# A second norm's factor applied after the feed-forward layers, with the rows transposed unscaled

### What is the reference?

```python
def _encoder_layer(x, ...):
    h = _layernorm(x, ln1_s, ln1_b)
    q = (h @ Wq + bq).reshape(b, t, H, DK)
    k = (h @ Wk + bk).reshape(b, t, H, DK)
    v = (h @ Wv + bv).reshape(b, t, H, DK)
    attn = _linear_attention(q, k, v).reshape(b, t, d)
    x = x + (attn @ Wo + bo)
    h = _layernorm(x, ln2_s, ln2_b)
    h = jax.nn.relu(h @ W1 + b1) @ W2 + b2
    return x + h
```

### What was edited?

For even n, `rstd` no longer writes a factor that `scale` applies. It writes two columns beside the row, the row's standard deviation (power 0.5) and its inverse (power -0.5). The residual's buffer is one column wider on either side for that: constant, 128 numbers, deviation, inverse. TensorE transposes 128 columns that begin at the row's second number and end with the deviation, which now carries the bias in place of the constant 1, so the result of `contract` is the wanted one times the deviation; `move` multiplies by the inverse as it adds, in two instructions of 128 columns (one per tile, each with its factor by row) in place of one of 256. ReLU lets a positive factor through. The row left out of the product is now number 0, not 127, and the folding matrix is changed accordingly. `add_bias` of even n waits for the transposes in place of `scale`. All five engines' lists of stages are in a changed order as well, in the start and in the loop.

```diff
-        b.xe = [sb(f"x{n}{k}", [P, TILES, D + 1]) for k in range(2)]
+        b.xe = [sb(f"x{n}{k}", [P, TILES, XW]) for k in range(2)]      # XW = D + 3
...
     def rstd(b, i, n):
             pool.wait_ge(b.s_squares.sem, b.s_squares.value(i, n))
+            if n % 2 == 0:
+                pool.tensor_tensor(b.xe[i % 2][:, :, X_STD:], b.ms[:, :].unsqueeze(2).to_broadcast([P, TILES, 2]),
+                                   halves[:, :, :], ALU.pow).then_inc(b.s_rstd.sem, 1)
+                return
...
     def add_bias(b, i, n):
-        pool.wait_ge(b.s_normed.sem, b.s_normed.value(i, n))
+        if k == 0:
+            pool.wait_ge(b.s_normed.sem, b.s_normed.value(i, l + 1))
+        else:
+            pool.wait_ge(b.s_tps.sem, b.s_tps.value(i, n))
...
     def move(b, i, n):
-        dve.tensor_tensor(x(b, i), b.ps[:, 0, 0:T].rearrange("p (t f) -> p t f", f=D), x(b, i), ALU.add)\
-            .then_inc(b.s_moved.sem, 1)
+        if n % 2 == 1:
+            dve.tensor_tensor(x(b, i), b.ps[:, 0, 0:T].rearrange("p (t f) -> p t f", f=D), x(b, i), ALU.add)\
+                .then_inc(b.s_moved.sem, 1)
+            return
+        for t in range(TILES):
+            last = dve.scalar_tensor_tensor(x(b, i)[:, t, :], b.ps[:, 0, t * P:(t + 1) * P],
+                                            b.xe[i % 2][:, t, X_RSTD:X_RSTD + 1], x(b, i)[:, t, :],
+                                            ALU.mult, ALU.add)
+        last.then_inc(b.s_moved.sem, 1)
...
     def transposes(b, i, n):
-        norm, src = (n + 1, b.xn) if n < 2 * LAYERS else (LAST, b.z)
-        pe.wait_ge(b.s_normed.sem, b.s_normed.value(i, norm))
+        if n % 2 == 1:
+            src = b.xe[i % 2][:, :, 2:2 + D]
+            pe.wait_ge(b.s_rstd.sem, b.s_rstd.value(i, n + 1))
+        else:
+            src = b.xn if n < 2 * LAYERS else b.z
+            pe.wait_ge(b.s_normed.sem, b.s_normed.value(i, n // 2 + 1))
```

VectorE's list in the start, at its end (the stages of chains A and B first):

```diff
             masked(B, 0, 0)
             divided(A, 0, 0)
             divided(B, 0, 0)
-            fold_matrix(2)
+            in_enter(C, 0)
+            modulation(1)
+            move(A, 0, 1)
+            move(B, 0, 1)
             scale(D_, 0, 1)
-            in_enter(C, 0)
-            fold_matrix(3)
-            less_means(1)
+            scale(C, 0, 1)
+            fold_matrix(4)
+            less_means(2)
             low(2)
-            move(B, 0, 1)
             low(3)
-            move(A, 0, 1)
-            less_means(2)
-            modulation(1)
-            scale(B, 0, 2)
-            scale(A, 0, 2)
-            fold_matrix(4)
-            fold_matrix(5)
-            fold_matrix(6)
-            scale(C, 0, 1)
-            fold_matrix(7)
```

TensorE's list in the start:

```diff
             first_rows(C)
+            parameters()
             first_rows(D_)
-            parameters()
+            modulation(0)
             fold_weights(0)
-            fold_weights(1)
-            modulation(0)
+            modulation(1)
             transposes(A, 0, 0)
             project_keys(A, 0, 0)
+            project_queries(A, 0, 0)
             transposes(B, 0, 0)
-            modulation(1)
+            fold_weights(1)
             project_keys(B, 0, 0)
-            project_queries(A, 0, 0)
+            sums(A, 0, 0)
             project_queries(B, 0, 0)
-            sums(A, 0, 0)
             sums(B, 0, 0)
             attend(A, 0, 0)
             attend(B, 0, 0)
+            out_project(B, 0, 0)
             out_project(A, 0, 0)
-            out_project(B, 0, 0)
+            out_project2(B, 0, 0)
+            out_project2(A, 0, 0)
             fold_weights(2)
             fold_weights(3)
-            out_project2(B, 0, 0)
-            out_project2(A, 0, 0)
```

### What does the profiler show before the change?

How to read it: one execution, slowest core, us unless ns; L and a number is a source line. 1 busy time by engine, 2 the same in 40 slices (tenths; PEclk the granted TensorE clock), 3 DMA queues, 4 the chain that set the end, 5 groups by cost and what they waited for, 6 DMA issues and landing times.

```text
span 615.6 us, 13067 instructions
## 1 busy us (share of the span) xinstructions
PE 576.7 (94%) x4562; PEld 540.8 (88%) x4562; DVE 437.6 (71%) x1433; ACT 391.8 (64%) x1378; POOL 266.6 (43%) x421
## 2 busy tenths in 40 slices
PE   4859999998999999998999999999999999999987
PEld 2439889998899999998899999998989999998876
DVE  4684576768886776768787676767787666667774
ACT  1654767696676666687676666588576666666551
POOL 5122366666314236656314246656324244446310
PEclk9678999999999999999999999999999999999998
DMA  9500051040000000000000000000000000000000
GB/s 275 170 4 1 2 194 43 1 172 1 2 18 19 2 1 2 2 1 2 2 18 19 2 1 2 2 1 2 2 19 18 1 2 2 1 2 1 2 18 18
DMA packets 10769, 16.04 MB, mean 26 GB/s; under 512 B 960, under 2 KB 8076, under 8 KB 10320
## 3 DMA queue, kind: packets, MB, share of 16 engines
q1 hardware_dynamic: 8208, 11.40, 5.8%
q0 software_dynamic: 880, 2.82, 1.6%
q10 hardware_dynamic: 1616, 0.98, 0.6%
HBM read 13.07 MB, written 2.14 MB: 25 GB/s over the span
## 4 chain that ended last, share of the span: by engine, by line
PE 83%; DVE 7%; ACT 6%; POOL 1%; issue 1%; DMA 1%; SPq 1%; DVEq 0%
PE psD L1533 20%; PE psB L1533 19%; PE psA L1533 18%; PE psC L1533 18%; PE psB L1590 1%; PE psD L1590 1%; PE psC L1590 1%; PE psA L1590 1%; DMA M<-in_attn_b 1%; PE psC L1639 1%; PE psB L1639 1%; PE psA L1639 1%; POOL guB L808 0%; ACT H L454 0%; POOL ziB L802 0%
## 5 line engine op out<-in xcount | busy, mean ns | idle before, releaser
L780 POOL TENSOR_TENSOR rstdD<-msD,neghalf 128x2 f32<-128x2 f32 x36 | 25.5, 710 | 71.5 <-ACT ziD L429 55.4
L780 POOL TENSOR_TENSOR rstdA<-msA,neghalf 128x2 f32<-128x2 f32 x36 | 25.7, 713 | 70.0 <-ACT eqkA L429 60.7
L780 POOL TENSOR_TENSOR rstdC<-msC,neghalf 128x2 f32<-128x2 f32 x36 | 25.6, 711 | 36.5 <-ACT eqkC L429 35.7
L780 POOL TENSOR_TENSOR rstdB<-msB,neghalf 128x2 f32<-128x2 f32 x36 | 25.0, 695 | 31.6 <-ACT eqkB L429 30.2
L1533 PE MATMUL psD<-w,H 128*128 128x128 f32 x256 | 31.5, 276 | 0.1
L1533 PE MATMUL psB<-w,H 128*128 128x128 f32 x256 | 31.3, 275 | 0.0
L1533 PE MATMUL psC<-w,H 128*128 128x128 f32 x256 | 31.2, 275 | 0.0
L1533 PE MATMUL psA<-w,H 128*128 128x128 f32 x256 | 31.2, 275 | 0.0
L1533 PEld LDWEIGHTS psD<-w,H 128*128 128x128 f32 x256 | 29.8, 192 | 0.3 <-ACT H L454 0.3
L1533 PEld LDWEIGHTS psA<-w,H 128*128 128x128 f32 x256 | 30.0, 192 | 0.0
L1533 PEld LDWEIGHTS psC<-w,H 128*128 128x128 f32 x256 | 30.0, 192 | 0.0
(11 more groups left out here) (556 smaller groups left out, 2422.9 us busy)
## 6 DMA issues: line engine op xcount, KB each, us to landing
M<-modulation_rows SPq DMA_DIRECT2D x2, 1280.0 KB, 8.5
M<-modulation_rows SPq DMA_DIRECT2D x1, 2560.0 KB, 8.7
out<-X SPq DMA_DIRECT2D x16, 128.0 KB, 1.9
w<-in_attn_W POOLq DMA_DIRECT2D x1, 1024.0 KB, 9.8
M<-in_attn_W SPq DMA_DIRECT2D x3, 256.0 KB, 5.9
X<-in_attn_x_in ACTq DMA_DIRECT2D x1, 512.0 KB, 4.3
wo<-in_attn_Wo POOLq DMA_DIRECT2D x1, 256.0 KB, 5.8
M<-in_attn_W ACTq DMA_DIRECT2D x1, 256.0 KB, 5.5
```

The lines of the kernel that those rows point to most:

```text
L780: pool.tensor_tensor(b.rstd[:, :], b.ms[:, :], neghalf[:, :], ALU.pow).then_inc(b.s_rstd.sem, 1)
```

### How fast was the old version?

| | before |
|---|---|
| median of three runs | 619.46 us |
| the profiled execution, its time and its span | 617.45 us, 615.6 us |
| TensorE busy | 576.7 us, 94% |
| VectorE busy | 437.6 us, 71% |
| ScalarE busy | 391.8 us, 64% |
| GpSimd busy | 266.6 us, 43% |
| mean granted clock of TensorE | 0.975 |

### What was predicted before the run?

The prediction took TensorE to bound the kernel, busy 576.7 of 615.6 us. It summed 619.5 - 5 (start) - 2 (loop) = 612.5 us, range 606 to 619.

### Did it help?

Change in run time: -0.44%.

The changed kernel takes 616.6 us (median of 6, 615.1 to 617.3) against 619.0 us before (median of 6, 618.2 to 620.2). The ratio is 0.9956, with a 95% interval of 0.9938 to 0.9975: 2.4 us less, where 7 were forecast. It is faster, but by a third of what was expected.

The account below looks back on a forecast made before the run.

Parts of the forecast that it names:

- The start: From 20 to 60 us: closing most of TensorE's long gap gives 4 to 5 us, less low clock maybe one more.
- The loop: From 60 to 560 us: VectorE loses about 9 us, nearly all hidden behind other chains; gain 1 to 3 us.
- may eat that: In a layer's chain: the power on four numbers a row may cancel the gain of about 0.15 us; no price.
- The way to the other side: Longer `move` and power, new loop order: 0.1 us more wait in each of 64 layers, 6 us; 622 us; slower 0.10.
- The end: From 560 to 600 us: TensorE's 5 us of idle time stays about as it is.

### Why was the prediction right on the start and wrong on the loop?

The forecast was 612.5 us, 7 us less than before, from 5 us in the start and 2 us in the loop. Measured were 616.6 us, 2.4 us less. (The loop is told by the time from the first feed-forward product `contract` of the profiled execution to the last; the start is what comes ahead of it.)

**The start: right.** The forecast read 5 us out of a wait of 5.6 us that TensorE had for `xnA`, the scaled rows of A, whose `scale` stood behind other stages in VectorE's list, and out of time at the low clock. The first `contract` comes 5.2 us earlier (48.38 for 53.55 us). It was said to come from the order of the lists, and nearly all of it does: with the old norms and the old loop, the new order of the start alone took 610.6 us, 8.3 us less than before, and cut that wait to 2.0 us, where the whole change has 1.6 us. Of the 8.3 us, 1.8 us came behind the last `contract` and not in the start, most of them from a granted clock of 1.00 in place of 0.66 over 5 us there. It also named what would remain: the stage `modulation(1)` still stands ahead of A's `move` in VectorE's list, and from 33.8 to 36.9 us the chain of waits runs through it.

**The loop: wrong, and this is the step that failed.** "I expect 1 to 3 us from the loop" became a loss of 5.3 us, the time from the first `contract` to the last having grown from 525.1 to 530.4 us. The forecast set 27 us of `scale` against 18 us of longer `move`s and took VectorE's being 9 us less busy, and a chain shorter by 0.15 us a layer, for a small gain. VectorE's busy time did fall, by 8.3 us; that this is so near the 9 us is in part luck, since a `move` grew by 0.19 us and not by 0.28 us. But the busy time of VectorE didn't set the time of the loop. The change moved work onto GpSimd, whose busy time grew by 21 us, since a power on four numbers a row takes 1.03 us where one on two took 0.71 us. The forecast gave that one clause ("may eat that") and no price. It also took TensorE's idle time, 12.5 us from 60 to 560 us, for a sign that nearly all of this is hidden behind the other chains; the loop lost 5.3 us while that idle time grew by 1 us. GpSimd, busy 43% of the span before, works through its list in order, and in each step the list carries the last `rstd`s, biases and gated rows of four chains, for which TensorE comes to wait.

**The main cause of the outcome** is that a new order of the start that takes off 8.3 us by itself was paired with an algebra that costs 5.1 us, 4.4 us of it in the loop: with the new start and the old loop the old norms took 610.6 us and the new ones 615.7 us. Two findings show how the algebra costs time. Splitting the power in two short ones, which releases the transposes 0.3 us earlier but takes up GpSimd 0.4 us longer each time, made the changed kernel 3.3 us slower (619.8 us), 2.0 us of it in the loop. And taking the inverse on VectorE, so that GpSimd's power is as short as before, brought the 615.7 us down to 613.2 us and shortened the loop by 1.3 us. Both act where GpSimd's list has D's power ahead of a bias and an `rstd` that TensorE needs, between the last `contract` of B and that of D: in the old order of the loop it took 12.12 us with the old norms, 12.54 us with the new ones and 12.20 us with the short power; in the new order 12.77 us, and 13.15 us with the power in two. So the longer power on GpSimd's list is a part of it, 1.3 us by the traces and 2.5 us by the medians; put alone into the old norms, where `scale` and the transposes behind it came later too, it lengthened the loop by 4.2 us. Of the rest, a `move` of two instructions accounts for some (put alone into the old norms it lengthened the loop by 1.2 us), and one stall between VectorE and GpSimd in the first step for 1.1 us. How the parts share what is left stays open.

**The way to the other side** was named rightly (the longer `move` and power, 0.1 us in each of 64 layers, 6 us) but held to be the unlikely case. It was the loop's actual outcome, 5.3 us; that the amounts are so near is luck, since the loss doesn't lie evenly in the layers: in each step half of it lies in one stretch. The part that named the new order of the loop comes, with the new norms, to 0.9 us between the times with the old and the new order, within their intervals, and to 1.7 us in the traces, among it a wait of 0.9 us a step for `xloD`, the low part of D's rows, that `expand(D)` has since it follows D's transposes at once. The 1.7 us are a balance. The new order is free of the stall of 1.1 us, and loses 1.3 us in the first step of the loop where TensorE waits for D's attention rows and for C's power. So the 4.4 us, measured in the old order, are not the algebra's exact share in the new one; the new order with the old norms was not run.

**The end** was forecast unchanged and is (36.6 for 37.0 us behind the last `contract`, both with the clock of 0.66 there).

### What carries over to other kernels?

A change that comes with a new order of stages is two changes: run the order with the old computation first, since here the order alone was worth more than both together (610.6 us against 616.6 us). Price a longer instruction by the in-order list that it stands in and by what stands behind it there, and not by the busy share of its engine, which was 43% for GpSimd. And where TensorE is full, compare the starts of the same product in two timelines: its idle time changed by 1 us where 5.3 us were lost.

### What did the runs show of the hardware?

A VectorE instruction that usually takes 0.35 us took 2.10 us while GpSimd ran one of 2.96 us. In the run with the new norms, the new start and the old loop, `in_enter(B)` of the next step, whose rows and addend are both in SBUF, met the subtraction that splits the experts' weights. The stage is two instructions, 0.61 us elsewhere. VectorE's timeline, then GpSimd's, then TensorE's wait for it in that window:

```profile
124.46 2.36 DVE L1056 SCALAR_TENSOR_TENSOR xB<-ziB,in_rstdB,xB 128x128 f32<-128x128 f32 x2
```

```profile
123.45 2.96 POOL L758 TENSOR_TENSOR wgu_lo<-M,wgu_hi 128x1280 fp32r<-128x1280 f32 x1
```

```profile
PE psB L1534 <- DVE kvB L1106: 1.1, 1, 1.1
```

With the old norms the subtraction came 0.8 us earlier, the same stage took 1.07 us, and TensorE didn't wait; in the changed kernel the stage came 0.5 us after the subtraction had ended, and took 0.61 us. The Trainium skill has this in "SBUF — State Buffer", section "Who interferes with whom": a VectorE instruction with two SBUF inputs contends with a GpSimd instruction that reads SBUF. The trace agrees. It also shows the other side: the VectorE instruction just ahead, which has one of its two inputs in PSUM, ran beside the same subtraction and took 0.41 us as its kind does elsewhere.

```profile
124.13 0.41 DVE L1100 SCALAR_TENSOR_TENSOR qpB<-eqkB,psB 128x256 f32<-128x256 f32 x1
```

The new `move` has one of its two inputs in PSUM as well; it met no long instruction of GpSimd in that run, only powers of 1.0 us (B's five times), and none of B's 32 instructions took over 0.353 us.

On GpSimd the power took 0.71 us for two numbers a row and 1.03 us for four, while an addition of 256 numbers a row takes 0.73 us. The reciprocal of two numbers a row on VectorE took 0.16 us.

The start of one order of stages is not one time: the granted clock of 20 to 30 us was 0.52, 0.67 and 1.00 in three kernels that differ there by next to nothing, and the first `contract` came at 50.8, 50.2 and 49.0 us. (Two other kernels had 0.65 and 1.00 there and reached it at 48.4 us both, so that this clock alone doesn't explain it.) Nor is the end: with a granted clock of 0.66 over 5 us behind the loop it took 36.6 to 37.0 us in six kernels, with 1.00 there 35.2 to 35.3 us in three. Differences of 1 to 2 us between kernels are therefore better read from the loop than from the medians.
